# Keys moved out of the layer-norm loop into units of 1024 tokens

**Profile.** One profiled execution on the slowest core, in us unless ns is written; L12 is line 12 of the kernel. 1 busy time (PEld: TensorE's weight loads), 2 busy tenths in 40 slices (PEclk: granted clock), 3 DMA queues, 4 the chain that ended last, 5 costly groups with the idle time before them and its releaser, 6 DMA issues.

```text
span 3033.4 us, 36486 instructions; the slowest of 8 cores (3029.2 to 3033.4 us)
## 1 busy us (share of the span) xinstructions
PE 2942.6 (97%) x14028; PEld 1340.5 (44%) x14312; DVE 714.0 (24%) x914; ACT 748.8 (25%) x893; POOL 206.0 (7%) x394
## 2 busy tenths in 40 slices
PE   4899999999999999999999999999999889999999
PEld 2444444444444444444444444444444344444444
DVE  4757774101010100000101010100000245222223
ACT  3545551100000000000100000000000575565661
POOL 1000000000000000000000000000000000000000
PEclk9999999999999999999999999999999999999999
DMA  9433234555655544555544444447654439444327
GB/s 229 128 77 67 60 69 94 89 90 90 97 90 91 91 76 78 90 90 91 91 77 77 77 76 77 77 77 160 125 90 77 131 101 235 115 117 109 81 76 213
DMA packets 133615, 306.71 MB, mean 101 GB/s; under 512 B 21960, under 2 KB 65096, under 8 KB 130888
## 3 DMA queue, kind: packets, MB, share of 16 engines
q0 software_dynamic: 54368, 212.89, 38.5%
q1 hardware_dynamic: 66680, 82.57, 10.4%
q10 hardware_dynamic: 12400, 8.92, 1.2%
HBM read 424.90 MB, written 50.33 MB: 157 GB/s over the span
## 4 chain that ended last, share of the span: by engine, by line
PE 94%; DMA 2%; issue 1%; DVE 1%; ACT 1%; DVEq 1%; POOL 0%; ACTq 0%; POOLq 0%
PE f_ps L688 40%; PE d_ps L716 20%; PE u_ps L645 10%; PE w_ps L809 5%; PE sc L758 4%; PE sm_ps L791 4%; PE o_ps L791 4%; PE fin L809 2%; DMA xt<-x 2%; PE kps L558 2%; ACT pt L1052 1%; PE sc L751 1%; PE sc L743 1%; DVE st_ln L1083 1%; PE u_rot L626 1%
## 5 line engine op out<-in xcount | busy, mean ns | idle before, releaser
L688 PE MATMUL f_ps<-xn,ring 128*128 128x512 bf16 x5519 | 1210.3, 379 | 6.0
L688 PEld LDWEIGHTS f_ps<-xn,ring 128*128 128x128 bf16 x5632 | 551.1, 98 | 664.5
L716 PE MATMUL d_ps<-ring,hfm 128*128 128x512 bf16 x2760 | 605.2, 379 | 2.9
L716 PEld LDWEIGHTS d_ps<-ring,hfm 128*128 128x128 bf16 x2816 | 275.5, 98 | 332.2
L1239 DVE SCALAR_TENSOR_TENSOR hfm<-f_ps,c_f,sg 128x1024 bf16<-128x1024 f32 x88 | 112.9, 1283 | 1081.9 <-PE f_ps L688 1079.9
L1008 ACT ACTIVATE sg<-f_ps,c_f 128x1024 f32<-128x1024 f32 x88 | 97.9, 1113 | 1081.5 <-PE f_ps L688 1081.5
L1052 ACT ACTIVATE pt<-sc,st_bneg 128x1024 bf16<-128x1024 f32 (+1 forms) x320 | 297.9, 982 | 193.1 <-PE sc L758 193.0
L645 PE MATMUL u_ps<-xn,ring 128*128 128x512 bf16 x1380 | 320.2, 379 | 1.5
L645 PEld LDWEIGHTS u_ps<-xn,ring 128*128 128x128 bf16 x1408 | 137.7, 98 | 165.8
L809 PE MATMUL w_ps<-oring,ob 128*128 128x512 bf16 x748 | 184.9, 379 | 1.9 <-DVE ob L1268 0.9
L1020 ACT ACTIVATE gout<-dtmp 128x512 bf16<-128x512 f32 x64 | 40.3, 630 | 582.4 <-DVE dtmp L1248 582.4
(11 more groups left out here) (94 smaller groups left out, 1410.9 us busy)
## 6 DMA issues: line engine op xcount, KB each, us to landing
ring<-wg POOLq DMA_DIRECT2D x88, 512.0 KB, 6.0
ring<-wu POOLq DMA_DIRECT2D x88, 512.0 KB, 6.0
ring<-wd POOLq DMA_DIRECT2D x88, 512.0 KB, 6.0
oring<-sp_o POOLq DMA_DIRECT2D x64, 512.0 KB, 7.5
xt<-x POOLq DMA_DIRECT2D x16, 1024.0 KB, 21.7
xw<-x SPq DMA_DIRECT2D x64, 256.0 KB, 6.0
y<-xw SPq DMA_DIRECT2D x64, 256.0 KB, 4.8
ring<-wq POOLq DMA_DIRECT2D x16, 512.0 KB, 7.2
```

Source lines behind the costliest of these rows:

```text
L688: mm = tensor.matmul(fps[:, po + q * 512:po + (q + 1) * 512], ring_ap(fb + 2 * ic + which, ec * 128, 128), xn[:, ec * S + half * 1024 + q ...
L716: mm = tensor.matmul(dps[:, t * 512:(t + 1) * 512], hfm[:, ic * 1024 + t * 128:ic * 1024 + (t + 1) * 128], ring_ap(pc, i * 512, 512), star ...
```

**Old kernel.**

- time, median of 3 runs: 3052.79 us (3034.47 to 3263.09)
- profiled execution, its own time: 3034.97 us
- its span, slowest core: 3033.4 us (all cores 3029.2 to 3033.4)
- TensorE matmul busy: 2942.6 us (97%)
- VectorE / ScalarE busy: 714.0 us (24%) / 748.8 us (25%)
- mean granted TensorE clock: 0.997
- first query unit starts on TensorE: 194.20 us

**Task.**

```python
xn = _layernorm(x)                                  # (8, 2048, 2048)
q, k, v = xn @ Wq.T, xn @ Wk.T, xn @ Wv.T           # 16, 4, 4 heads of 128
q, k = rope(rms_norm(q, q_norm_w), rms_norm(k, k_norm_w))
bias = graph_scale * (Rq @ Rk^T)                    # Rq, Rk from xn, 12 heads of 32, 4 of them symmetrised
s = softmax(causal(q @ k^T / sqrt(128) + bias)) @ v @ Wo.T
f = (silu(xn @ gate_w.T * gate_s) * (xn @ up_w.T * up_s)) @ down_w.T * down_s
out = x + s * silu(f)
```

**Change tried.** The front loop holds only the layer norm, the transposes (now into two buffers of PSUM, one copy of 2048 columns for each tile in place of two of 1024) and the values, two tiles behind. x is loaded from SyncE's queue, the value weights first on GpSimd's, and the first six weight pieces are released by the layer norm of tiles 11 to 16. The keys become eight units of 1024 tokens that run ahead of the query units, in the same loop and with the same buffers; the angles are loaded whole, behind the last tile of x.

```diff
-NKU = 16
+NKU = 8
 NCF = 1 + 1 + 3 + 12 + 2 * NIC
-NQK = 32
+NQK = NKU + 32
 NUNIT = NQK + 12
...
-            tp = PA.enter_context(nc.psum_tensor("tp", [128, E], BF16))
+            tp = PA.enter_context(nc.psum_tensor("tp", [128, 2 * E], BF16))
             vps = PA.enter_context(nc.psum_tensor("vps", [128, 2 * 512], F32))
-            kps = PA.enter_context(nc.psum_tensor("kps", [128, 2 * 512], F32))
-            ksm = PA.enter_context(nc.psum_tensor("k_sum", [128, 512], F32))
-            krt = PA.enter_context(nc.psum_tensor("k_rot", [128, 512], F32))
...
-            if i < P_Q:
-                eng.wait_ge(kM, NKU - 4 + i + 1)
-            elif i < P_F:
-                eng.wait_ge(uM, 2 * (i - P_Q + 1))
+            if i < P_F:
+                eng.wait_ge(uM, 2 * (i + 1))
...
         def unit(u):
+            if u < NKU:
+                return "k", u // 2, u % 2
             if u < NQK:
-                return "q", u // 2, u % 2
+                return "q", (u - NKU) // 2, u % 2
             return "r", (u - NQK) // 2, u % 2
...
-                def load_x(t):
-                    if t >= 4:
-                        gpsimd.wait_ge(aX, t - 3)
-                    gpsimd.dma_start(
-                        out=xt[:, (t % 4) * E:(t % 4 + 1) * E],
-                        in_=_ap(x_h, t * 128 * E, [[E, 128], [1, E]]),
-                    ).then_inc(xL[t % 4], 16)
-
...
-                load_x(0)
-                load_wv(0)
-                load_wv(1)
-                load_x(1)
-                load_wv(2)
-                load_wv(3)
-                load_x(2)
-                load_x(3)
+                for i in range(4):
+                    load_wv(i)
                 for i in range(NSLOT):
+                    gpsimd.wait_ge(aX, (11, 12, 13, 14, 15, 16)[i])
                     load_piece(i)
-                    load_x(4 + i)
-                for t in range(4 + NSLOT, NTT):
-                    load_x(t)
                 for i in range(NSLOT, N_PIECE):
                     piece_used(gpsimd, i - NSLOT)
                     load_piece(i)
...
-                def store_k(n):
-                    oc, qd = n % 4, n // 4
-                    sync.wait_ge(kO, n + 1)
+                def load_x(t):
                     sync.dma_start(
-                        out=_ap(spk_h, oc * 128 * S + qd * 512, [[S, 128], [1, 512]]),
-                        in_=uout[:, (n % 4) * 1024:(n % 4) * 1024 + 512],
-                    ).then_inc(uS[n % 4], 16)
-
-                def load_angles(qd):
-                    for dst, src in ((cosf, cosf_h), (sinf, sinf_h)):
-                        sync.dma_start(out=dst[:, qd * 512:(qd + 1) * 512],
-                                       in_=_ap(src, qd * 512, [[S, 128], [1, 512]])
-                                       ).then_inc(csL[qd], 16)
-
+                        out=xt[:, (t % 4) * E:(t % 4 + 1) * E],
+                        in_=_ap(x_h, t * 128 * E, [[E, 128], [1, E]]),
+                    ).then_inc(xL[t % 4], 16)
+
+                load_x(0)
                 sync.dma_start(out=cb[:, :], in_=cb_h.ap()).then_inc(iI, 16)
-                sync.wait_ge(xL[2], 16)
+                load_x(1)
+                sync.wait_ge(wvL[1], 16)
+                load_x(2)
+                load_x(3)
                 sync.dma_start(out=cf[:, :], in_=cf_h.ap()).then_inc(iL, 16)
-                for t in range(NTT + 4):
-                    if t < NTT:
+                for t in range(NTT):
+                    if t + 4 < NTT:
                         sync.wait_ge(aX, t + 1)
-                    if t % 4 == 1 and t < NTT:
-                        load_angles(t // 4)
-                    if 4 <= t:
+                        load_x(t + 4)
+                    if t + 4 == NTT:
+                        sync.dma_start(out=cosf[:, :], in_=cosf_h.ap()).then_inc(csL, 16)
+                        sync.dma_start(out=sinf[:, :], in_=sinf_h.ap()).then_inc(csL, 16)
+                    if t >= 4:
                         store_v(t - 4)
-                    if t >= 6:
-                        store_k(t - 6)
+                for t in range(NTT - 4, NTT):
+                    store_v(t)
                 sync.dma_start(out=downs_b[:, :], in_=_ap(downs_h, 0, [[0, 128], [1, E]])
                                ).then_inc(iD, 16)
-                store_k(NKU - 2)
-                store_k(NKU - 1)
                 for u in range(NUNIT):
                     kind, oc, hh = unit(u)
                     st = uout[:, (u % 4) * 1024:(u % 4 + 1) * 1024]
-                    if kind == "q":
+                    if kind == "k":
+                        sync.wait_ge(uO, u + 1)
+                        sync.dma_start(
+                            out=_ap(spk_h, oc * 128 * S + hh * 1024, [[S, 128], [1, 1024]]),
+                            in_=st).then_inc(uS[u % 4], 16)
+                    elif kind == "q":
...
 
                 def transposes(t):
                     tensor.wait_ge(aX, t + 1)
-                    for hf in range(2):
-                        if t >= 1:
-                            tensor.wait_ge(aE, 2 * (t - 1) + hf + 1)
-                        for j in range(8 * hf, 8 * hf + 8):
-                            mm = tensor.transpose(
-                                tp[:, j * 128:(j + 1) * 128],
-                                xnt[:, (t % 2) * E + j * 128:(t % 2) * E + (j + 1) * 128],
-                                ident)
-                        mm.then_inc(aT, 1)
+                    if t >= 2:
+                        tensor.wait_ge(aE, t - 1)
+                    for j in range(NEC):
+                        mm = tensor.transpose(
+                            tp[:, (t % 2) * E + j * 128:(t % 2) * E + (j + 1) * 128],
+                            xnt[:, (t % 2) * E + j * 128:(t % 2) * E + (j + 1) * 128],
+                            ident)
+                    mm.then_inc(aT, 1)
 
                 def value(t):
-                    tensor.wait_ge(aE, 2 * (t + 1))
+                    tensor.wait_ge(aE, t + 1)
...
-                def k_sums(n):
...
-                def k_rot(n):
...
-                def k_nsum(n):
...
-                def key(n):
...
-                for t in range(NTT + 4):
-                    n = t - 4
-                    if t < NTT:
-                        transposes(t)
-                    v = value_at(t)
-                    if 1 <= n and t <= NTT + 1:
-                        k_sums(n - 1)
-                    if v is not None:
-                        value(v)
-                    if 1 <= n and t <= NTT + 1:
-                        k_rot(n - 1)
-                    if 0 <= n:
-                        key(n)
-                    if 1 <= n and t <= NTT + 1:
-                        k_nsum(n - 1)
+                transposes(0)
+                transposes(1)
+                for t in range(2, NTT):
+                    value(t - 2)
+                    transposes(t)
+                value(NTT - 2)
+                value(NTT - 1)
...
-                    pc = P_Q + u // 2
+                    pc = P_K + u // 2
...
-                        if u == 0:
-                            if ec == 1:
-                                k_rot(NKU - 2)
...
                 def evac_t(t):
-                    for hf in range(2):
-                        scalar.wait_ge(aT, 2 * t + hf + 1)
-                        scalar.copy(
-                            _ap(xn, 8 * hf * S + t * 128, [[NEC * S, 128], [S, 8], [1, 128]]),
-                            _ap(tp, hf * 1024, [[E, 128], [128, 8], [1, 128]]),
-                        ).then_inc(aE, 1)
+                    scalar.wait_ge(aT, t + 1)
+                    scalar.copy(
+                        _ap(xn, t * 128, [[NEC * S, 128], [S, NEC], [1, 128]]),
+                        _ap(tp, (t % 2) * E, [[2 * E, 128], [128, NEC], [1, 128]]),
+                    ).then_inc(aE, 1)
...
-                for t in range(NTT + 5):
-                    n = t - 4
-                    if n >= 1:
-                        k_inverse(n - 1)
-                    if t < NTT:
-                        evac_t(t)
+                for t in range(NTT):
+                    evac_t(t)
                     if t + 2 < NTT:
                         inverse_std(t + 2)
-                    if n >= 1:
-                        k_square2(n - 1)
-                    v = value_at(t)
-                    if v is not None:
-                        evac_v(v)
-                    if 0 <= n < NKU:
-                        k_square(n)
+                    if t >= 2:
+                        evac_v(t - 2)
+                evac_v(NTT - 2)
+                evac_v(NTT - 1)
...
-                for t in range(NTT + 5):
-                    n = t - 4
-                    if n >= 2:
-                        k_max(n - 2)
-                    if t + 1 < NTT:
-                        layer_norm(t + 1)
+                for t in range(NTT - 1):
+                    layer_norm(t + 1)
                     if t + 2 < NTT:
```

(131 more changed lines are left out.)

**Outcome.** About level: a run takes 0.31% less time than it did.

The kernel now takes 3026.38 us (median of 14 runs, lowest 3026.06), against 3036.36 us of before measured beside it (lowest 3033.61): a ratio of 0.9969, 95% interval 0.9959 to 0.9978. That is 8 to 9 us faster, where 25 us were forecast. In some runs of these kernels the cores of one die show a lower granted clock and the time is longer; such runs are left out of the ratios, and of the medians of the experiments.

The account below looks back on a forecast made before the run. The front was taken as bound by round trips, not TensorE; a front ending near 97 to 102 us plus 68 us of keys starts queries near 169 us, 25 us earlier: 3034.5 becomes 3010 us, 8 in 10 between 2990 and 3036 us.

Parts of the forecast that it names:

- The bound of the front: First 194 us: not bound by TensorE; each 9.91 us tile period is linked by round trips through VectorE and ScalarE.
- 4.6 us were forecast: Front loop without keys: VectorE's cost per tile, with the aggregate and the drains, about 4.6 us.
- The front's end at 97 to 102 us: Front ends near 97 us, or 102 us with a slow start of TensorE and weight pieces in the way.
- 83 + 12 us: End of front: VectorE's 83 us, then the last tile's statistics, transposes, copy and values, some 12 us.
- 80 us of them: Front transfers: 16.8 MB of x and 2.1 MB of value weights at 237 GB/s take 80 us.
- in the way: Front: weight pieces, with a slow start of TensorE, put its end at 102 us instead of near 97 us.
- 9 + 16 x 4.6 = 83 us: Front: the time VectorE needs for its tiles, 83 us, beside 80 us of transfers.
- the upper forecast: End of the front at 102 us, with a slow start of TensorE and the weight pieces in the way.
- The keys without gaps, 68 us: Key units behind the front: 16 x 3.62 us and some 10 us of small matmuls on TensorE, 68 us without gaps.
- A first query unit at 169 us: After front and keys: query units start near 169 us instead of 194.20 us, 25 us earlier.
- what the front gains reaches the end: Behind 300 us TensorE has next to no gaps, so the front's gain shortens the whole kernel.
- The forecast way to a slower end: Front: tile period stays at 10 us through x buffers, value stores and lower clock; front ends near 175 us, time about 3083 us.

**Why the prediction was wrong in size.**

**The main cause of the measured outcome.** Of 25 us forecast the change gained 8 to 9 us. The new front, with the keys taken out of the tile loop, was worth some 20 us, and some 12 us of that were lost again to one late store of values (128 KB). With the two angle loads (1 MB each) moved behind the twelfth value store, and nothing else, the kernel took 3013.3 and 3015.7 us, where the changed kernel takes 3026.3 us and the kernel before 3033 to 3035 us.

**The bound of the front: right.** The forecast was that the front of before is held by round trips and not by TensorE's work. In the first 200 us the matmuls of the keys waited 20.4 us for VectorE and ScalarE before, and for nothing after, which is about the 20 us. The tile period fell from 9.91 to 4.86 us, and VectorE, with 4.1 us of work a tile (2.47 + 0.26 + 1.35) and a wait of 0.79 us for ScalarE, set it (4.6 us were forecast). Not all of that fall is gain: the key unit of 512 tokens that stood in the period now takes 4.0 us behind the loop, so 9.91 us became 8.9. It was the loop and not the queue: with the loop changed, the angles moved and x back on GpSimd's queue the lowest time was 3012.8 us, and with x moved in the kernel before alone the time was 0.15% longer. The loop also has a second PSUM buffer for the transposes, and no run takes the keys out without it; but the transposes of before waited for ScalarE's copy only once, 2.9 us.

**The front's end at 97 to 102 us: wrong, and this is the step that failed.** (Its own terms, 83 + 12 us, make 95 and not 97 us.) The first key unit starts at 123.18 us. Two terms were off.

- The larger one was left out: the forecast counted x and the value weights as the only transfers of the front, 80 us of them, and allowed a few microseconds for weight pieces "in the way". At 80 us the change sets more on the same engines: 2 MB of angles, issued ahead of the ninth value store on one queue, and one weight piece for each of the last tiles. The store was issued at 83.06 us and landed at 112.6 us, 29.6 us later, where its buffer was wanted after 16.3 us. That held ScalarE's value copy for 13.37 us and TensorE for 11.22 us; behind this standstill the granted clock was 0.50 of full speed (the lower level of 1.2 GHz) until 119 us, and 32 value matmuls took 9.91 us instead of 7.07. The two make 14.1 us.
- It takes both loads. With the pieces held until the last tile, and the angles left ahead of the stores, the store landed after 10.1 us and the kernel took 3012.9 us. With the angles on another queue at about the same time, and the pieces as they were, the kernel took 3020.6 us: more than half of the loss stayed. The Trainium skill, page "DMA: Bandwidth & Descriptors", section "Queues, rings and completion order", says that each DMA engine takes the descriptors of one ring in order and goes round between the rings that have work; the trace agrees, as the store landed 3.1 us after the second angle load ahead of it (81.19 + 28.3 = 109.5 us). The same page's section "Issuing engines are not separate DMA queues" says that a second issuing queue saves only the time of issuing. For x that agrees (0.8 us at the first key unit between the two queues); for the angles it does not, as 4 to 6 us came back with the same bytes. The late store itself then landed after 23.9 us, but the store before it, issued ahead of the angles, took 22.7 us instead of 16.6: the second queue moves the load and does not take it away.
- The smaller term was mis-sized. VectorE was to be done at 9 + 16 x 4.6 = 83 us, as though the transfers ran beside it. It ends its last normalisation at 98.6 us: it waits 18.7 us for x, 11.2 of them behind the first tile, and the period is 0.26 us longer, 4.2 us over 16 tiles. The value weights were priced at the 2.1 MB that land. With the wait of x for those weights taken away as well, x came earlier, the weights later, and 2.3 us were gained at the first key unit. Without the pause the first key unit starts at 107.9 us, 5.9 us behind the upper forecast.

**The keys without gaps, 68 us: nearly right.** They take 63.9 us (123.18 to 187.1) with no gap on TensorE.

**The sum.** A first query unit at 169 us was forecast (the terms 102 + 68 make 170), 187.1 us was measured: 5.9 us of a slower start and 15.3 us of the pause and what hangs on it, less 4.1 us of shorter keys, on top of the 170 us. That what the front gains reaches the end was about right: the first query unit came 7.1 us earlier and the time fell by 8 to 9 us; with the angles moved it came 22.4 us earlier and the time fell by 18 to 20 us. The forecast way to a slower end, a period that stays at 10 us, did not come. The value stores on the queue of x, which it named, did the harm, but at the end of the front and not in each tile. The measured time lies between the stated 2990 and 3036 us because that range is wide, not because the loss was seen.

**What to carry to other kernels.**

A store that frees a small ring of buffers belongs ahead of bulk loads on its queue. When a loop is made faster, its stores have less time: four buffers gave a store 16.3 us here, three periods of 4.86 us and 1.7 us, and at the old period of 9.91 us the same count gives an estimated 31 us, more than the 29.6 us that the late store took. Look also at what is issued in the last quarter of such a loop for the stage behind it: here the angles did no harm without the weight pieces beside them, the pieces without the angles brought the store to 17.0 us, just past its limit and without a pause of TensorE, and together they cost some 12 of 20 us. Whether more store buffers would do as well as another order, no run shows. A wait of an engine on a store's buffer (here 13.37 us in ScalarE's timeline) followed back to the issue of the store shows at once which loads stood ahead of it.

**What was not expected of the hardware.**

Between 80 and 100 us the weight pieces, which are converted from fp32 to bf16 on the way, moved 1.86 MB in 62.9% of the engines' time, and SyncE's queue 2.27 MB in 39.8%: 1.86 / (0.629 x 20 us) = 148 GB/s of engine time against 2.27 / (0.398 x 20 us) = 285 GB/s. In the kernel with the angles moved the same stretch gives 147 against 294 GB/s (2.31 MB in 78.6%, 1.45 MB in 24.7%). A converted megabyte, counted as it lands, took nearly twice the engine time of a plain one. Weighing transfers by their landed size, as the forecast did, understates them.
